# Statistics sums behind each fourth step's first product in place of ahead of it, with variance behind the split and coefficients behind the xl

## The chip, the cores and the metric

The kernel runs on one core of one Trainium2 chip. The metric is the device time of one execution in microseconds (us). A core has TensorE (PE: matmuls; PEld are its weight loads), VectorE (DVE), ScalarE (ACT), GpSimd (POOL) and SyncE (SP, which here only issues transfers). Each engine works through its own list of instructions in the order in which it is written; engines wait for each other by semaphores.

## The reference

The input x has the shape (2, 128, 256, 256): batch, channel, rows, columns. It is normalised in 32 groups of 4 channels, convolved with a separate kernel for each channel that is the product of a row part and a column part, and added back:

```python
def _gn(v, G=32, eps=1e-5):
    g = v.reshape(B_, G, C_ // G, H_, W_)
    m = jnp.mean(g, axis=(2, 3, 4), keepdims=True)
    s = jnp.var(g, axis=(2, 3, 4), keepdims=True)
    return ((g - m) / jnp.sqrt(s + eps)).reshape(v.shape)

def _ssm_kernel(A_re, A_im, C_re, C_im, log_dt, L):
    dtA = dt[:, None] * A
    K = C * (jnp.exp(dtA) - 1.0) / A
    vand = jnp.exp(dtA[:, :, None] * jnp.arange(L, dtype=dtA.real.dtype))
    return 2.0 * jnp.einsum('chn,hnl->chl', K, vand).real

# k1, k2: for rows and columns, forward and backward parts of _ssm_kernel side by side
y = jnp.fft.irfftn(u_f * k_f, s=(P1, P2), axes=(-2, -1))[..., :L1, :L2]
y = y + jnp.einsum('bhxy,ch->bchxy', u, D)
x = x + y      # u = _gn(x)
```

## The kernel before

The convolution is done as matmuls with Toeplitz matrices W, one axis after the other. The work is cut into 128 pairs: pair n is two channels of one image, four pairs make a group of four channels for both images (group g = n // 4), and two pairs make a unit of one image, which is loaded and stored as a block of 1 MB. For each pair:

- ScalarE, `split(n)`: u_sb = x times a coefficient plus a shift (L649), and xh, its float16 part (L656). It needs the group's coefficients u_coef.
- POOL, `low(n)`: xl = u_sb - xh, the float16 rest (L474). `residual(n)`: t_sb = x times t_coef plus a shift, in two instructions (L484).
- TensorE, `first_product(n)`: 24 matmuls of xh and xl with W into z_ps (L782).
- ScalarE, `z_hi(n)`: zh, the float16 part of z_ps (L664). VectorE, `z_lo(n)`: zl, the rest, in two instructions (L962).
- TensorE, `second_product(n)`: 24 matmuls of zh and zl with W into y_ps (L801). It waits for zl and for `results(n - 1)`, which empties y_ps.
- VectorE, `results(n)`: t_sb += y_ps times a factor, in two instructions (L984). SyncE stores it.

The statistics of a group are made some steps ahead: VectorE sums x (`sums(n)`, L949 and L952), ScalarE takes the squares of the means' deviations (`deviation`, L632 to L639), TensorE sums over the partitions by a matmul with ones, float32, in two passes (`both_sums`, L762; the mean of group g and the variance of group g - 1 at once; the last one is `dev_sum`, L754), ScalarE adds epsilon (`variance`, L625), and POOL makes the inverse root and the coefficients in nine small instructions (`newton`, L450 to L466), of which the sixth, L461, completes u_coef.

The Toeplitz rows are not an input: they are made in eight parts of 16 channels each, while the pairs of the part before are being multiplied. This table work stands at fixed steps in each engine's list (`tables(j)`): VectorE reduces angles (L991, L996), ScalarE takes sines and exponentials (L614, L619), POOL multiplies (L431: ang, osc, g_a), TensorE sums the modes (`mode_sums`, L852, which waits for POOL's last g_a) and the factor (`y_factor`, L858), VectorE makes the rows: `rows_out` (L1015, L1017), `rows_high` (L1034, two instructions from SBUF to SBUF) and `rows_low` (L1040), all ahead of that step's z_lo. The second part has a denser table of its own in steps 2 to 14; the third begins in step 0.

What sets the order is a loop over j = 0 to 127 that is written out for each engine; step j issues on TensorE first_product(j + 1) and second_product(j), on ScalarE split(j + 3) and z_hi(j + 1), on POOL low(j + 3) and residual(j + 3), on VectorE z_lo(j + 1) and results(j). No scheduler reorders it. In each fourth step (j = 4, 8, ..., 120) the statistics of group j // 4 + 1 are finished; split(j + 4) is the first that needs them.

Of the kernel before, what the change touches and what calls it, by code (L numbers as in the profile page):

```python
# [18 lines left out]
G = C // GC  # L19
# [32 lines left out]
SPLIT_LEAD = 3  # L52
# [7 lines left out]
def conv_block(nc, x, D, params, coefs, out):  # L60
# [6 lines left out]
    with ctx:  # L67
# [167 lines left out]
        def x_pair(n):  # L235
            c = 2 * (n % 2)
            return x_sb[:, n // 2 % 8, c:c + 2, :]
# [15 lines left out]
        def dev_count(gg):  # L253
            return 2 * gg + 2 if gg < 2 else gg + 4
# [155 lines left out]
        def _(pool):  # L410
# [30 lines left out]
            def newton(gg):  # L441
                q, k = gg % 2, gg % 4
                m, r = negm[:, q, :], u_coef[:, k, 0, :]
                d = d_bc[:, GC * gg:GC * gg + GC].unsqueeze(1).to_broadcast([P, 2, GC])

                def wide(col):
                    return col.unsqueeze(2).to_broadcast([P, 2, GC])

                pool.wait_ge(ve_done, gg + 1)
                pool.tensor_tensor(r0[:, q, :], ve[:, q, :], minus_half[:, :], ALU.pow).then_inc(rec_done, 1)  # L450
                pool.wait_ge(rec_done, gg + 1)
                pool.tensor_tensor(nw[:, q, 0:2], r0[:, q, :], r0[:, q, :], ALU.mult).then_inc(nw_done, 1)
                pool.wait_ge(nw_done, gg * 4 + 1)
                pool.tensor_tensor(nw[:, q, 2:4], nw[:, q, 0:2], ve[:, q, :], ALU.mult).then_inc(nw_done, 1)
                pool.wait_ge(nw_done, gg * 4 + 2)
                pool.tensor_scalar(nw[:, q, 4:6], nw[:, q, 2:4], -0.5 * U_SCALE, 1.5 * U_SCALE, ALU.mult, ALU.add
                                   ).then_inc(nw_done, 1)
                pool.wait_ge(nw_done, gg * 4 + 3)
                pool.tensor_tensor(r, nw[:, q, 4:6], r0[:, q, :], ALU.mult).then_inc(nw_done, 1)
                pool.wait_ge(nw_done, gg * 4 + 4)  # L460
                pool.tensor_tensor(u_coef[:, k, 1, :], r, m, ALU.mult).then_inc(coef_done, 1)  # L461
                pool.tensor_tensor(t_coef[:, k, 0, :, :], d, wide(r), ALU.mult).then_inc(coef_done, 1)
                pool.wait_ge(coef_done, gg * 4 + 2)
                pool.tensor_tensor(t_coef[:, k, 1, :, :], t_coef[:, k, 0, :, :], wide(m), ALU.mult).then_inc(coef_done, 1)
                pool.wait_ge(coef_done, gg * 4 + 3)
                pool.tensor_scalar(t_coef[:, k, 0, :, :], t_coef[:, k, 0, :, :], 1.0, None, ALU.add).then_inc(coef_done, 1)  # L466

            def low(n):
                if n >= PAIRS:
                    return  # L470
                pool.wait_ge(xh_done, n + 1)
                if n >= 4:
                    pool.wait_ge(s1_done, n - 3)
                pool.tensor_tensor(xl[:, n % 4], u_sb[:, n % 4], xh[:, n % 4], ALU.subtract).then_inc(xl_done, 1)  # L474

            def residual(n):
                if n >= PAIRS:
                    return
                U, kk, b = n // 2, n // 4 % 4, n // 2 % 2
                pool.wait_ge(coef_done, 4 * (n // 4) + 4)  # L480
                if U >= 4:
                    pool.wait_ge(stored[U % 4], 16 * (U // 4))
                for c in (2 * (n % 2), 2 * (n % 2) + 1):
                    ins = pool.tensor_scalar(t_sb[:, U % 4, c, :], x_sb[:, U % 8, c, :],  # L484
                                             t_coef[:, kk, 0, b, c:c + 1], t_coef[:, kk, 1, b, c:c + 1],
                                             ALU.mult, ALU.add)
                ins.then_inc(t_done, 1)
# [54 lines left out]
            for j in range(PAIRS):  # L542
                if j == 1:
                    newton(1)
                if j and j % 4 == 0 and j // 4 + 1 < G:
                    newton(j // 4 + 1)
                low(j + SPLIT_LEAD)
                residual(j + SPLIT_LEAD)
                tables(j)

        @block.scalar
        def _(act):
# [68 lines left out]
            def variance(gg):  # L621
                q = gg % 2
                ps = 8 * ((gg + 1) % 2)
                act.wait_ge(stat_ps, dev_count(gg))
                act.activation(ve[:, q, :], st_ps[:, ps + 4:ps + 6], ACT.Identity, bias=eps_gn[:, 0:1]  # L625
                               ).then_inc(ve_done, 1)
# [15 lines left out]
            def split(n):  # L642
                if n >= PAIRS:
                    return
                kk, b = n // 4 % 4, n // 2 % 2
                act.wait_ge(coef_done, 4 * (n // 4) + 1)
                if n >= 4:
                    act.wait_ge(xl_done, n - 3)
                act.activation(u_sb[:, n % 4],  # L649
                               x_pair(n).rearrange("p c (s q t) -> p (c s) t q", s=2, t=2),  # L650
                               ACT.Identity, bias=u_coef[:, kk, 1, b:b + 1], scale=u_coef[:, kk, 0, b:b + 1]
                               ).then_inc(u_done, 1)
                act.wait_ge(u_done, n + 1)
                if n >= 4:
                    act.wait_ge(s1_done, n - 3)
                act.activation(xh[:, n % 4], u_sb[:, n % 4], ACT.Copy).then_inc(xh_done, 1)  # L656

            def z_hi(n):
                if n >= PAIRS:
                    return  # L660
                act.wait_ge(s1_done, n + 1)
                if n >= 2:
                    act.wait_ge(s2_done, 2 * n - 2)
                act.activation(zh[:, n % 2], z_ps[:, n % 2].rearrange("p i (a r t) -> p (i a) t r", a=2, t=2)  # L664
                               [:, :, ::-1, ::-1], ACT.Copy, scale=Z_SCALE).then_inc(zh_done, 1)
# [49 lines left out]
            unit_squares(3)  # L715
            group_squares(1)
            for j in range(PAIRS):
                if j and j % 4 == 0 and j // 4 + 1 < G:
                    variance(j // 4 + 1)
                if j == 1:  # L720

                    z_hi(j + 1)
                    split(j + SPLIT_LEAD)
                else:
                    split(j + SPLIT_LEAD)
                    z_hi(j + 1)
                if j == 0:
                    variance(1)
                if j == 2:
                    deviation(2)  # L730
                if j and j % 4 == 0 and j // 4 + 2 < G:
                    deviation(j // 4 + 2)
                tables(j)

        @block.tensor
        def _(pe):
# [28 lines left out]
            def first_product(n):  # L765
                if n >= PAIRS:
                    return
                g = n // 4
                if n >= 2 and n % 4 == 0:
                    pe.wait_ge(w_loaded[g % 2], 16 * ((g + 1) // 2))  # L770
                pe.wait_ge(xl_done, n + 1)
                if n >= 2:
                    pe.wait_ge(zl_done, n - 1)
                for i in range(2):
                    row = 4 * (2 * (n % 2) + i)
                    if n < 2:
                        pe.wait_ge(w_first[n][i], 16)
                    for t in range(2):
                        n_mm = 0
                        for s in range(2):  # L780
                            for u, half in ((xh, 0), (xh, 1), (xl, 0)):
                                ins = pe.matmul(z_ps[:, n % 2, i, L * t:L * t + L], u[:, n % 4, 2 * i + s, t, :],  # L782
                                                W[:, g % 2, row + half, s:s + L], start=n_mm == 0, stop=n_mm == 5)
                                n_mm += 1
                ins.then_inc(s1_done, 1)
# [131 lines left out]
            keep_clock_up(2)  # L917
            first_product(0)
            for j in range(PAIRS):
                if j and j % 4 == 0 and j // 4 + 1 < G:  # L920
                    if j // 4 + 2 < G:
                        both_sums(j // 4 + 2)
                    else:
                        dev_sum(j // 4 + 1)
                first_product(j + 1)
                if j == 0:
                    dev_sum(1)
                tables(j)
                second_product(j)
                if j == 1:  # L930
                    mean_sum(2)
# [324 lines left out]
```

## Time and profile before

| what | value |
|---|---|
| device time, median of 3 runs | 739.09 us (739.08 to 739.09) |
| the profiled execution: device time, span | 739.07 us, 737.3 us |
| TensorE busy | 715.8 us, 97% of the span |
| POOL busy | 635.2 us, 86% |
| VectorE busy | 596.0 us, 81% |
| ScalarE busy | 529.6 us, 72% |
| granted TensorE clock, mean | 0.995 |

The span reaches from the first to the last instruction; the device time is 1.77 us more. Busy shares are averages over the whole span, which has an opening, in which the first parts of the table are made, and a long even stretch.

### The profile page before, as it was taken

Reading aid. Unit: us, or ns where it says so; the run is one execution under the profiler, and the core shown is the slowest. Engines: PE = TensorE matmul, PEld = TensorE weight load, DVE = VectorE, ACT = ScalarE, POOL = GpSimd, SP = SyncE. Lnnn points to the kernel's source line nnn. Section 1 sums busy time; section 2 is a strip of 40 time slices with the busy share of each in tenths; the row PEclk is TensorE's granted clock in tenths of the full one; section 3 lists DMA queues with packets and bytes.
Section 4 is the critical chain, followed back from the end, with each engine's and each line's share of the span. In section 5 each row is a group of like instructions: output and inputs, shape, how many; then the busy total and the mean of one; then the engine's idle time right before and its main releaser. Section 6 shows DMA issues by size and latency. Waiting matters only on the chain.

```text
span 737.3 us, 17626 instructions
## 1 busy us (share of the span) xinstructions
PE 715.8 (97%) x6826; PEld 630.1 (85%) x6826; DVE 596.0 (81%) x1037; ACT 529.6 (72%) x669; POOL 635.2 (86%) x779
## 2 busy tenths in 40 slices
PE   4898999999999999999999999999999999999998
PEld 3777888888888888888888888888888888888887
DVE  8985999789977798878987799777997877775545
ACT  6888779676777778766896767777777667676651
POOL 2399999999989998999989999899989987877770
PEclk9899999999999999999999999999999999999999
DMA  8574787976777876877778867778758788645343
GB/s 310 193 209 143 219 271 239 299 238 228 243 261 257 266 227 214 282 245 246 248 248 251 249 224 244 267 244 282 217 200 291 244 264 248 227 160 168 123 135 148
DMA packets 135762, 170.93 MB, mean 232 GB/s; under 512 B 3200, under 2 KB 69760, under 8 KB 135680
## 3 DMA queue, kind: packets, MB, share of 16 engines
q1 hardware_dynamic: 135680, 169.82, 70.7%
q8 instruction: 54, 0.88, 0.5%
q14 instruction: 28, 0.23, 0.1%
HBM read 101.39 MB, written 67.63 MB: 229 GB/s over the span
## 4 chain that ended last, share of the span: by engine, by line
PE 88%; POOL 7%; ACT 2%; issue 2%; DVE 1%; DMA 0%; POOLq 0%
PE y_ps L801 43%; PE z_ps L782 42%; POOL xl L474 2%; POOL t_sb L484 2%; PE gen_ps L852 1%; POOL ang L431 1%; ACT u_sb L563 1%; PE st_ps L762 0%; PE p_turn L829 0%; POOL g_a L431 0%; PE z_ps L801 0%; DMA a_in<-in_params 0%; POOL osc L431 0%; PE p_kturn L829 0%; ACT osc L614 0%
## 5 line engine op out<-in xcount | busy, mean ns | idle before, releaser
L782 PE MATMUL z_ps<-W,xh 128*128 128x256 f16 x2048 | 344.3, 273 | 2.5 <-POOL xl L474 1.7
L801 PE MATMUL y_ps<-W,zh 128*128 128x256 f16 x2032 | 342.9, 273 | 1.0 <-DVE t_sb L984 1.0
L474 POOL TENSOR_TENSOR xl<-u_sb,xh 128x1024 f16<-128x1024 f32 x128 | 273.6, 2138 | 35.1 <-ACT xh L656 32.2
L782 PE MATMUL z_ps<-W,xl 128*128 128x256 f16 x1024 | 278.5, 272 | 0.0
L801 PE MATMUL y_ps<-W,zl 128*128 128x256 f16 x1016 | 275.3, 271 | 0.0
L962 DVE SCALAR_TENSOR_TENSOR zl<-z_ps,zh 128x512 f16<-128x512 f32 x256 | 164.5, 684 | 129.0 <-ACT zh L664 128.8
L664 ACT ACTIVATE zh<-z_ps 128x1024 f16<-128x1024 f32 x128 | 130.8, 1022 | 129.6 <-PE z_ps L782 127.6
L782 PEld LDWEIGHTS z_ps<-W,xh 128*128 128x128 f16 x2048 | 198.8, 98 | 28.4 <-POOL xl L474 2.0
L801 PEld LDWEIGHTS y_ps<-W,zh 128*128 128x128 f16 x2032 | 194.8, 96 | 29.1 <-issue 1.0
L484 POOL TENSOR_SCALAR t_sb<-x_sb,t_coef 128x512 f32<-128x512 f32 x256 | 204.7, 809 | 0.0
L984 DVE SCALAR_TENSOR_TENSOR t_sb<-y_ps,y_bc,t_sb 128x512 f32<-128x512 f32 x254 | 177.9, 741 | 0.7 <-PE y_ps L801 0.7
L649 ACT ACTIVATE u_sb<-x_sb,u_coef 128x1024 f32<-128x1024 f32 x128 | 170.9, 1335 | 6.5 <-POOL u_coef L461 6.5
L949 DVE BATCH_NORM_STATS2 bst<-x_sb 128x6 f32<-128x512 f32 x240 | 152.7, 678 | 0.0
L656 ACT ACTIVATE xh<-u_sb 128x1024 f16<-128x1024 f32 x128 | 135.3, 1057 | 4.1
L801 PEld LDWEIGHTS y_ps<-W,zl 128*128 128x128 f16 x1016 | 100.8, 99 | 12.6
L782 PEld LDWEIGHTS z_ps<-W,xl 128*128 128x128 f16 x1024 | 100.7, 98 | 12.3
L450 POOL TENSOR_TENSOR r<-ve,minus_half 128x2 f32<-128x2 f32 x32 | 23.2, 726 | 22.8 <-ACT ve L625 22.8
L625 ACT ACTIVATE ve<-st_ps,eps_gn 128x2 f32<-128x2 f32 x32 | 8.4, 262 | 47.0 <-PE st_ps L762 45.2
L431 POOL TENSOR_TENSOR ang<-turned,steps 128x512 f32<-128x512 f32 (+1 forms) x42 | 37.6, 904 | 0.0
L996 DVE SCALAR_TENSOR_TENSOR osc<-osc,ang 128x512 f32<-128x512 f32 (+1 forms) x21 | 23.0, 1103 | 0.0
L431 POOL TENSOR_TENSOR osc<-osc,ang 128x512 f32<-128x512 f32 (+1 forms) x21 | 22.9, 1093 | 0.0
L991 DVE TENSOR_SCALAR osc<-ang,phase 128x512 f32<-128x512 f32 (+1 forms) x21 | 22.1, 1083 | 0.0
(160 smaller groups left out, 369.5 us busy)
## 6 DMA issues: line engine op xcount, KB each, us to landing
x_sb<-in_x SPq DMA_DIRECT2D x64, 1024.0 KB, 6.1
out<-t_sb SPq DMA_DIRECT2D x63, 1024.0 KB, 5.4
W<-v_rows SPq DMA_DIRECT2D x31, 1032.0 KB, 8.3
W<-v_rows SPq DMA_DIRECT2D x8, 129.0 KB, 3.8
g_b<-osc SPq DMA_DIRECT2D x12, 64.0 KB, 4.1
v_rows<-v SPq DMA_DIRECT2D x32, 16.0 KB
out<-t_sb SPq DMA_DIRECT2D x1, 512.0 KB, 2.7
out<-t_sb SPq DMA_DIRECT2D x2, 256.0 KB, 2.3
```

The costliest lines, as they stand in the source:

```text
L431: return pool.tensor_tensor(out, a, b, op)
L450: pool.tensor_tensor(r0[:, q, :], ve[:, q, :], minus_half[:, :], ALU.pow).then_inc(rec_done, 1)
L474: pool.tensor_tensor(xl[:, n % 4], u_sb[:, n % 4], xh[:, n % 4], ALU.subtract).then_inc(xl_done, 1)
L484: ins = pool.tensor_scalar(t_sb[:, U % 4, c, :], x_sb[:, U % 8, c, :], t_coef[:, kk, 0, b, c:c + 1], t_coef[:, kk, 1, b, c:c + 1], ALU.mul ...
L649: act.activation(u_sb[:, n % 4], x_pair(n).rearrange("p c (s q t) -> p (c s) t q", s=2, t=2), ACT.Identity, bias=u_coef[:, kk, 1, b:b + 1] ...
L656: act.activation(xh[:, n % 4], u_sb[:, n % 4], ACT.Copy).then_inc(xh_done, 1)
L664: act.activation(zh[:, n % 2], z_ps[:, n % 2].rearrange("p i (a r t) -> p (i a) t r", a=2, t=2) [:, :, ::-1, ::-1], ACT.Copy, scale=Z_SCAL ...
L782: ins = pe.matmul(z_ps[:, n % 2, i, L * t:L * t + L], u[:, n % 4, 2 * i + s, t, :], W[:, g % 2, row + half, s:s + L], start=n_mm == 0, sto ...
L801: ins = pe.matmul(second_out(n, i, s), z[:, n % 2, 2 * i + t, s, :], W[:, w, row + half, t:t + L], start=n_mm == 0, stop=n_mm == 5)
L949: dve.bn_stats(bst[:, q, u, c + i, :], x_sb[:, U % 8, c + i, :]).then_inc(bn_done, 1)
L962: ins = dve.scalar_tensor_tensor(zl[:, k, :, s, :], z_v[:, :, 1 - s, ::-1], Z_SCALE, zh[:, k, :, s, :], ALU.mult, ALU.subtract)
L984: dve.scalar_tensor_tensor(t_v, y_v, y_bc[:, ch + i:ch + i + 1], t_v, ALU.mult, ALU.add).then_inc(y_done, 1)
```

## The change

On all three engines code moves within step j, for j = 4, 8, ..., 120; what is computed stays the same, and so do the waits. On TensorE the sums go behind first_product(j + 1). On ScalarE variance, which waits for the sums, goes behind split(j + 3) and ahead of z_hi(j + 1). On POOL newton, which waits for variance, goes behind low(j + 3) and ahead of residual(j + 3).

```diff
@@ gpsimd
             for j in range(PAIRS):
                 if j == 1:
                     newton(1)
+                low(j + SPLIT_LEAD)
                 if j and j % 4 == 0 and j // 4 + 1 < G:
                     newton(j // 4 + 1)
-                low(j + SPLIT_LEAD)
                 residual(j + SPLIT_LEAD)
                 tables(j)
@@ scalar
             for j in range(PAIRS):
-                if j and j % 4 == 0 and j // 4 + 1 < G:
-                    variance(j // 4 + 1)
                 if j == 1:
                     z_hi(j + 1)
                     split(j + SPLIT_LEAD)
                 else:
                     split(j + SPLIT_LEAD)
+                    if j and j % 4 == 0 and j // 4 + 1 < G:
+                        variance(j // 4 + 1)
                     z_hi(j + 1)
@@ tensor
             for j in range(PAIRS):
+                first_product(j + 1)
+
                 if j and j % 4 == 0 and j // 4 + 1 < G:
                     if j // 4 + 2 < G:
                         both_sums(j // 4 + 2)
                     else:
                         dev_sum(j // 4 + 1)
-                first_product(j + 1)
                 if j == 0:
                     dev_sum(1)
                 tables(j)
```

POOL's list in step 12, before (ang is the table work of step 11; r to t_coef are newton(4); xl is low(15), the t_sb behind it residual(15)):

```order
L431 TENSOR_TENSOR ang<-turned,steps 128x512
L450 TENSOR_TENSOR r<-ve,minus_half 128x2
L452 TENSOR_TENSOR nw<-r 128x2
L454 TENSOR_TENSOR nw<-nw,ve 128x2
L456 TENSOR_SCALAR nw<-nw 128x2
L459 TENSOR_TENSOR u_coef<-nw,r 128x2
L461 TENSOR_TENSOR u_coef<-u_coef,negm 128x2
L462 TENSOR_TENSOR t_coef<-d_bc,u_coef 128x8
L464 TENSOR_TENSOR t_coef<-t_coef,negm 128x8
L466 TENSOR_SCALAR t_coef<-t_coef 128x8
L474 TENSOR_TENSOR xl<-u_sb,xh 128x1024
L484 TENSOR_SCALAR t_sb<-x_sb,t_coef 128x512 x2
```

The same place of POOL's list with the change:

```order
L431 TENSOR_TENSOR ang<-turned,steps 128x512
L474 TENSOR_TENSOR xl<-u_sb,xh 128x1024
L450 TENSOR_TENSOR r<-ve,minus_half 128x2
L452 TENSOR_TENSOR nw<-r 128x2
L454 TENSOR_TENSOR nw<-nw,ve 128x2
L456 TENSOR_SCALAR nw<-nw 128x2
L459 TENSOR_TENSOR u_coef<-nw,r 128x2
L461 TENSOR_TENSOR u_coef<-u_coef,negm 128x2
L462 TENSOR_TENSOR t_coef<-d_bc,u_coef 128x8
L464 TENSOR_TENSOR t_coef<-t_coef,negm 128x8
L466 TENSOR_SCALAR t_coef<-t_coef 128x8
L484 TENSOR_SCALAR t_sb<-x_sb,t_coef 128x512 x2
```

The xl of low(15) now stands directly behind ang, and all nine instructions of newton(4) behind it; residual(15) stays where it was.

ScalarE's list in step 8, before (ve is variance(3), u_sb and xh are split(11), zh is z_hi(9), the last u_sb is split(12)):

```order
L625 ACTIVATE ve<-st_ps,eps_gn 128x2
L649 ACTIVATE u_sb<-x_sb,u_coef 128x1024
L656 ACTIVATE xh<-u_sb 128x1024
L664 ACTIVATE zh<-z_ps 128x1024
L632 ACTIVATE negm<-st_ps 128x2
L635 ACTIVATE sq<-st,negm 128x1 x2
L639 ACTIVATE st<-sq,st 128x1 x2
L649 ACTIVATE u_sb<-x_sb,u_coef 128x1024
```

The same place with the change:

```order
L649 ACTIVATE u_sb<-x_sb,u_coef 128x1024
L656 ACTIVATE xh<-u_sb 128x1024
L625 ACTIVATE ve<-st_ps,eps_gn 128x2
L664 ACTIVATE zh<-z_ps 128x1024
L632 ACTIVATE negm<-st_ps 128x2
L635 ACTIVATE sq<-st,negm 128x1 x2
L639 ACTIVATE st<-sq,st 128x1 x2
L649 ACTIVATE u_sb<-x_sb,u_coef 128x1024
```

The wait for the sums now stands behind split(11) and directly ahead of z_hi(9).

## Rows read from the trace of the kernel before

**Rows 1.** The page, part 4: share of the chain that ended last, by engine.
```profile
PE 88%; POOL 7%; ACT 2%; issue 2%; DVE 1%; DMA 0%; POOLq 0%
```

**Rows 2.** Busy us of PE, PEld, DVE, ACT, POOL; then clock, DMA share, GB/s.
```profile
56.00:103.00 47.00, 43.21 (x387) 36.84 (x386) 37.82 (x59) 35.50 (x49) 45.76 (x55) 1.00 0.64 199
103.00:150.00 47.00, 47.00 (x484) 41.71 (x485) 38.89 (x69) 37.04 (x46) 45.84 (x54) 1.00 0.85 272
```

**Rows 3.** Waits of TensorE, 37 to 104 us: total us, times, longest.
```profile
PE z_ps L782 <- POOL xl L474: 1.7, 2, 1.2
```

**Rows 4.** The chain in order of time, from 102 us: start, us, what.
```profile
102.96 1.10 PE gen_ps L852 x64
...
109.45 2.65 PE y_ps L801 x24
112.09 0.12 PE st_ps L762 x2
...
120.15 0.14 PE gen_ps L858 x2
```

**Rows 5.** Timeline of POOL, steps 8 and 11 to 12: start, us, instruction.
```profile
94.49 0.72 POOL L450 TENSOR_TENSOR r<-ve,minus_half 128x2 f32<-128x2 f32 x1
...
97.34 2.13 POOL L474 TENSOR_TENSOR xl<-u_sb,xh 128x1024 f16<-128x1024 f32 x1
...
113.70 1.54 POOL L484 TENSOR_SCALAR t_sb<-x_sb,t_coef 128x512 f32<-128x512 f32 x2
115.19 1.06 POOL L431 TENSOR_TENSOR ang<-turned,steps 128x512 f32<-128x512 f32 x1
116.20 0.79 POOL L450 TENSOR_TENSOR r<-ve,minus_half 128x2 f32<-128x2 f32 x1
```

**Rows 6.** Timeline of ScalarE, step 9: split(12) and z_hi(10).
```profile
96.63 1.33 ACT L649 ACTIVATE u_sb<-x_sb,u_coef 128x1024 f32<-128x1024 f32 x1 [3.78 <-POOL u_coef L461]
...
98.96 1.01 ACT L664 ACTIVATE zh<-z_ps 128x1024 f16<-128x1024 f32 x1
```

**Rows 7.** Timeline of VectorE and TensorE; L1034's row has min/median/max in ns.
```profile
72.02 1.29 DVE L962 SCALAR_TENSOR_TENSOR zl<-z_ps,zh 128x512 f16<-128x512 f32 x2 [2.90 <-ACT zh L664]
...
74.11 0.38 PE L801 MATMUL y_ps<-W,zh 128*128 128x256 f16 x2 [0.53 <-DVE t_sb L984]
...
103.99 0.39 PE L801 MATMUL y_ps<-W,zh 128*128 128x256 f16 x2
...
105.04 1.29 DVE L962 SCALAR_TENSOR_TENSOR zl<-z_ps,zh 128x512 f16<-128x512 f32 x2 [1.24 <-ACT zh L664]
...
L1034 DVE TENSOR_SCALAR v<-krow,rl x16: 340/355/1779, 30.7 to 628.3; 128x256 f16<-128x256 f32 x16
...
114.62 2.04 DVE L1034 TENSOR_SCALAR v<-krow,rl 128x256 f16<-128x256 f32 x2
...
117.52 1.28 DVE L962 SCALAR_TENSOR_TENSOR zl<-z_ps,zh 128x512 f16<-128x512 f32 x2
...
120.13 0.39 PE L801 MATMUL y_ps<-W,zh 128*128 128x256 f16 x2
```

**Rows 8.** Timeline of ScalarE, POOL, VectorE and TensorE, steps 72 to 74.
```profile
435.43 0.26 ACT L625 ACTIVATE ve<-st_ps,eps_gn 128x2 f32<-128x2 f32 x1 [1.75 <-PE st_ps L762]
...
436.56 0.72 POOL L450 TENSOR_TENSOR r<-ve,minus_half 128x2 f32<-128x2 f32 x1
...
439.36 0.68 DVE L996 SCALAR_TENSOR_TENSOR osc<-osc,ang 128x512 f32<-128x512 f32 x1
...
440.11 1.32 ACT L649 ACTIVATE u_sb<-x_sb,u_coef 128x1024 f32<-128x1024 f32 x1
...
443.37 1.02 ACT L664 ACTIVATE zh<-z_ps 128x1024 f16<-128x1024 f32 x1 [0.85 <-PE z_ps L782]
...
446.35 1.27 DVE L962 SCALAR_TENSOR_TENSOR zl<-z_ps,zh 128x512 f16<-128x512 f32 x2
...
449.60 0.38 PE L801 MATMUL y_ps<-W,zh 128*128 128x256 f16 x2
```

## The prediction

> **What bounds the kernel now.** I read the page first: the chain that ended last is TensorE for 88% and GpSimd (POOL) for 7% of the span [rows 1]. Then the chain in order of time: from 102.96 us on it holds TensorE alone, product behind product, up to the last results [rows 4]. Then the waits of TensorE and the busy time by stretches: what TensorE still waits for lies before 104 us, and there POOL is the full engine, 45.76 of 47.00 us busy between 56 and 103, against 43.21 for TensorE; in the next 47 us TensorE is busy for all of it and POOL still for 45.84 [rows 2, 3]. So there are two stages. In the opening (up to about step 10) POOL sets the pace, since it has both the steps' own work and the table work of the second part; behind it TensorE runs without a gap, and only a new wait of TensorE or a shorter stream can move the end.
>
> I write first(n) and second(n) for the two products of pair n. Step j issues first(j+1) and second(j), and a product takes 2.65 us.
>
> **The sums on TensorE.** In 30 steps the two passes of the sums move from ahead of first(j+1) to behind it. Nothing is added or removed. Ahead of a first product they cost 0.12 us of the chain. The nearest row for the new place is the factor product of L858, also float32 with the ones, which already stands between a first and a second product: 0.14 us, and it is wider (32 columns) [rows 4]. 28 of the 30 lie in the gapless stretch, so the bounds are 28 x 0.02 = 0.6 us more and, if the sums vanished between the products, 28 x 0.12 = 3.4 us less. I take 0, since L858 shows a cost in that very place.
>
> **Later by one product.** The variance on ScalarE waited for the sums at the head of the step; now they end 2.65 us later, and split(j+3) goes first, in the time in which ScalarE sat idle. What stands behind variance is z_hi(j+1). It waits for first(j+1) anyway, and then for the sums (0.14) and variance (0.26): at most 0.40 us later. Its margin: second(j+1) starts two products, 5.29 us, after the end of first(j+1). Before it come z_hi, 1.01 us [rows 6], and from z_lo's start to the second product's start 2.09 us (72.02 to 74.11, a place where TensorE really waited for results, so this is the shortest way) [rows 7]. That is 3.1, margin 2.2. No cost, and if the cover were gone, 0.4 us each.
>
> **The gapless steps.** On POOL, low(j+3) now runs ahead of newton, which waits for variance and then still has nine instructions. low costs 2.13 us [rows 5], so newton starts 2.14 later (the next start behind a low) and the coefficients land 2.14 later, unless POOL has to wait for variance, which comes 2.65 later. Who waits for them is split(j+4) on ScalarE, and behind it z_hi(j+2). Step 72 has the least room [rows 8]. Newton starts at 436.56 and split(76) at 440.11. From newton's start to a split that waits for it are 2.14 (94.49 to 96.63 [rows 5, 6]), so 1.41 are spare. Variance would end at 435.43 + 0.26 + 2.65 = 438.34; low ends at 436.56 + 2.14 = 438.70; so newton doesn't wait, and split(76) starts at 440.84, 0.73 late. z_hi(74) comes 2.33 behind the start of a split (96.63 to 98.96): 443.17, and it had to wait for TensorE until 443.37. So nothing moves. The unknown is that VectorE table work can slow newton's small instructions, at this place by two operations of up to 0.68 us each, 1.4 together; then z_hi(74) is 1.2 late at most. z_lo(74) started at 446.35, second(74) at 449.60: 446.35 + 2.09 = 448.44, so 1.16 are spare. Still no cost, or a few hundredths. residual(j+3) keeps its place behind both, and SyncE's queue keeps its order; its loads wait for residual of a block that is needed sixteen steps later.
>
> **The opening, no gain.** TensorE waits 1.7 us for xl in two places [rows 3]; one of them is first(11), where low(11) stood behind newton(3). Low first takes 2.85 off it. But the mode sums behind first(11) wait for POOL's last sum of g_a, and that comes after newton(3), low(11) and residual(11) in either order, on an engine that has no idle time to give: the mode sums still start at 102.96, second(10) still not before 104. The gain is overtaken.
>
> **The opening, the loss.** Here newton started when POOL was free, long after variance, so all that follows it is 2.14 later at once:
> - Step 8: newton(3) 94.49 to 96.63. split(12), which already waited 3.78 us for it, starts at 98.77 in place of 96.63 [rows 5, 6].
> - ScalarE works without a pause from there: z_hi(10) 98.96 to 101.10. z_lo(10) then starts behind it at 102.14, second(10) 2.09 later at 104.23, against 103.99 before [rows 7]: only 0.24 lost, since TensorE had stood at the mode sums.
> - VectorE: z_lo(11), which waited for ScalarE, 105.04 to 107.18, and from there it has work up to the v rows of L1034, which begin at 114.62: now about 116.7 [rows 7].
> - At 114.62 L1034 met POOL: two of them took 2.04 us, where one normally takes 0.355 and the longest took 1.779. The first ended just after POOL's ang did (115.19 + 1.06 = 116.25), and newton(4) with its small instructions came next and let it pass. With the change low(15), 2.14 us long, stands in newton(4)'s place, from 116.20 to 118.34. L1034 arrives inside it and is held until 118.34: 2.09 later than before.
> - z_lo(13) then starts at 117.52 + 2.09 = 119.61 and second(13) at 121.70 in place of 120.13 [rows 7]: **1.57 us**.
>
> Behind this TensorE is 1.57 us late against ScalarE and VectorE, which catch up in the next steps, and nothing later takes it back, since the rest is gapless. The sum is made against the profiled execution: 739.07 (span 737.30 and 1.77 around it), 0.02 under the median of 739.09. 739.07 + 0 + 0 + 1.57 = **740.6 us**, 0.21% more.
>
> How long a held VectorE instruction waits is the weak spot. The row: at 114.62 POOL was in t_sb, which ended at 115.24; L1034 did not pass there but only behind the next POOL instruction, ang. Held over one instruction more, the first of newton(4), it would lose 0.8 us more here: 741.4, the upper end of this term; the lower end is 0.24, if it is not held at all. The Trainium skill, page "SBUF — State Buffer", section "Who interferes with whom", says that VectorE and GpSimd share one pair of ports, that whichever starts first keeps it for the whole instruction, and that the other is blocked until that ends. By that rule L1034 passes at 118.34, the sum stays 740.6; the trace agrees that it is blocked, but the 1.779 us show it held over two instructions, not one.
>
> **Rivals.**
> - Not slower: VectorE gets past POOL. If L1034 is not held in low(15) (it comes before 116.2, or passes between ang and low), second(13) is late only by what second(10) was: 0.24, or 0.9 if VectorE's 0.68 us table work slows newton(3). 739.3 to 740.0. For it: a shift of ScalarE below 1.5 us would do. Against it: the shift is 2.14 by rows, and ang held L1034 already. Chance 0.24.
> - A wait in the gapless steps. If u_coef comes more than about 1.4 us later than I reckon at steps like 72 (each 16 steps, seven of them), second(j+2) waits; half a us each gives 3.5 more, 742 to 744.5. For it: POOL is 45.84 of 47 busy early on. Against: the 1.16 spare just take the worst that I could add. Chance 0.10.
> - Faster: the sums vanish between the products, 3.4 less, 737.3 with the loss. Against it stands L858. Chance 0.05.
> - The forecast: 0.61, its own range 740.3 to 741.4, astride the bound.
>
> **How the numbers follow.** 0.2% of the time, 1.5 us, is about what a measurement of this kernel can tell from no change; the bound above is 740.57. Of the forecast's 0.61 I put 0.37 above it and 0.24 below, since 1.57 barely passes 1.5. Slower: 0.37 + 0.10 = 0.47. Same: 0.24 + 0.24 = 0.48. Faster: 0.05. The range leaves out the faster case, most of the gapless waits and the very edges: 739.2 to 742.0.
>
> **What would show it.** In the changed profile: sums between L782 and L801 at the same 0.12 to 0.14; r of newton directly behind xl; u_sb of split(12) near 98.8, L1034 starting near 116.7 with more than 1 us, second(13) near 121.7 with TensorE idle before it for VectorE; from there no idle time of TensorE. Wrong if L1034 is short there, if TensorE waits after 130 us, if the mode sums start well away from 103, or if the sums cost nothing.

## The result and the profile after

The changed kernel takes 740.65 us (median of 12 runs, 740.63 to 741.09), the kernel before 739.10 us (12 runs beside it): a ratio of 1.0019, 95% interval 1.0011 to 1.0027. That is 1.55 us slower. The forecast was 740.6.

The profiled execution after took 740.65 us with a span of 738.8. Its busy times and the shares of the chain that ended last:

```profile
span 738.8 us, 17626 instructions
PE 716.5 (97%) x6826; PEld 630.6 (85%) x6826; DVE 599.1 (81%) x1037; ACT 528.0 (71%) x669; POOL 632.0 (86%) x779
PE 84%; POOL 8%; DVE 3%; ACT 2%; issue 2%; DMA 0%; POOLq 0%; ACTq 0%; DVEq 0%
```

Busy times hardly move; TensorE's share of the chain falls from 88 to 84% [rows 1], since the chain now runs over POOL, ScalarE and VectorE up to 121.69 us, where before it was TensorE alone from 102.96 on [rows 4]. On VectorE the lines are numbered one higher than before from here on (L1034 of the forecast is L1035).

The instructions of TensorE that waited in the changed kernel, by its timeline from 102.9 us on:

```profile
102.95 1.10 PE L852 MATMUL gen_ps<-g_a,osc 128*32 128x16 f32 x64 [0.33 <-POOL g_a L431]
104.62 0.38 PE L801 MATMUL y_ps<-W,zh 128*128 128x256 f16 x2 [0.56 <-DVE t_sb L985]
121.69 0.38 PE L801 MATMUL y_ps<-W,zh 128*128 128x256 f16 x2 [0.78 <-DVE t_sb L985]
```

The mode sums stand where they stood (102.95, before 102.96). The third row is second(13): 121.69, before 120.13, so 1.56 us later [rows 7]. It is the last row on which TensorE waited. Far behind it, second(123) starts 1.56 later too (the first row is of the changed kernel, the second of the kernel before):

```profile
714.50 0.38 PE L801 MATMUL y_ps<-W,zh 128*128 128x256 f16 x2
...
712.94 0.38 PE L801 MATMUL y_ps<-W,zh 128*128 128x256 f16 x2
```

So all of the loss lies ahead of 121.69 us and nothing behind it adds or gives back. POOL and VectorE just ahead of that place, by their timelines:

```profile
113.72 1.53 POOL L484 TENSOR_SCALAR t_sb<-x_sb,t_coef 128x512 f32<-128x512 f32 x2
115.21 1.05 POOL L431 TENSOR_TENSOR ang<-turned,steps 128x512 f32<-128x512 f32 x1
116.22 2.13 POOL L474 TENSOR_TENSOR xl<-u_sb,xh 128x1024 f16<-128x1024 f32 x1
118.30 0.77 POOL L450 TENSOR_TENSOR r<-ve,minus_half 128x2 f32<-128x2 f32 x1
...
116.97 1.79 DVE L1035 TENSOR_SCALAR v<-krow,rl 128x256 f16<-128x256 f32 x2
118.68 0.87 DVE L1041 SCALAR_TENSOR_TENSOR v<-krow,rl,v 128x256 f16<-128x256 f32 x2
119.61 1.27 DVE L963 SCALAR_TENSOR_TENSOR zl<-z_ps,zh 128x512 f16<-128x512 f32 x2
```

The two v rows start at 116.97, inside low(15) on POOL (116.22 to 118.35), and take 1.79 us. Their end, 118.76, is 0.41 behind that of POOL's xl, about one normal length (0.355). z_lo(13) starts at 119.61 and second(13) 2.08 behind it.

### The profile page after: what moved, and what is told of

Its sections match the earlier page's. It is cut to its first block, busy times and chain, and to the rows that moved or that the text cites. A ratio compares the mean times of both kernels' runs of the same rounds, so it can differ in the third digit from the quotient of the medians.

```text
span 738.8 us, 17626 instructions
## 1 busy us (share of the span) xinstructions
PE 716.5 (97%) x6826; PEld 630.6 (85%) x6826; DVE 599.1 (81%) x1037; ACT 528.0 (71%) x669; POOL 632.0 (86%) x779
## 4 chain that ended last, share of the span: by engine, by line
PE 84%; POOL 8%; DVE 3%; ACT 2%; issue 2%; DMA 0%; POOLq 0%; ACTq 0%; DVEq 0%
PE y_ps L801 41%; PE z_ps L782 40%; POOL xl L474 3%; POOL t_sb L484 2%; POOL ang L431 1%; PE gen_ps L852 1%; ACT u_sb L563 1%; ACT u_sb L649 1%; DVE t_sb L985 0%; DVE zl L963 0%; PE st_ps L762 0%; PE p_turn L829 0%; PE z_ps L801 0%; POOL osc L431 0%; DVE bst L950 0%
## 5 line engine op out<-in xcount | busy, mean ns | idle before, releaser
L649 ACT ACTIVATE u_sb<-x_sb,u_coef 128x1024 f32<-128x1024 f32 x128 | 171.4, 1339 | 23.7 <-POOL u_coef L461 23.7
L782 PEld LDWEIGHTS z_ps<-W,xl 128*128 128x128 f16 x1024 | 100.7, 98 | 12.3
L450 POOL TENSOR_TENSOR r<-ve,minus_half 128x2 f32<-128x2 f32 x32 | 24.7, 771 | 15.7 <-ACT ve L625 15.7
L992 DVE TENSOR_SCALAR osc<-ang,phase 128x512 f32<-128x512 f32 (+1 forms) x21 | 22.1, 1085 | 0.0
```

The lines of the kernel that those rows point to most:

```text
L649: act.activation(u_sb[:, n % 4], x_pair(n).rearrange("p c (s q t) -> p (c s) t q", s=2, t=2), ACT.Identity, bias=u_coef[:, kk, 1, b:b + 1] ...
```

## The experiments

All eight start from the kernel before or from the changed one. Each ratio is to the kernel before, timed beside it.

**Only POOL's part of the change**, made on the kernel before.

```diff
+                low(j + SPLIT_LEAD)
                 if j and j % 4 == 0 and j // 4 + 1 < G:
                     newton(j // 4 + 1)
-                low(j + SPLIT_LEAD)
```

> Only POOL's part of the change: low(j+3) ahead of newton; sums and variance stay at the head of the step. My theory (the loss comes from newton's delay by one low in steps 8 and 12, where POOL was behind): split(12) starts near 99.2 us as with the whole change, low(15) stands at 116.2, second(13) starts near 121.7, time 740.6 us. Rival (the loss comes from the sums and the variance, which end 2.65 us later): second(13) near 120.1, time 739.1.

Measured: 743.63 us (742.07 to 745.43) against 738.95, ratio 1.0064 (1.0047 to 1.0081). The opening came as expected: second(13) 122.02, 1.89 later, some 0.35 of it since the whole stream began later here (mode sums at 103.31). The total did not. The profiled execution, 745.43 us, has two later waits of TensorE, 1.70 us each (269.08 and 530.65). The first of them, with VectorE and POOL ahead of it, by their timelines:

```profile
269.08 0.38 PE L801 MATMUL y_ps<-W,zh 128*128 128x256 f16 x2 [1.70 <-DVE t_sb L984]
...
261.78 4.97 DVE L991 TENSOR_SCALAR osc<-ang,phase 128x256 f32<-128x256 f32 x2
...
261.85 0.73 POOL L431 TENSOR_TENSOR g_a<-g_a,g_b 128x256 f32<-128x256 f32 x1
262.52 1.06 POOL L431 TENSOR_TENSOR ang<-turned,steps 128x512 f32<-128x512 f32 x1
263.53 2.14 POOL L474 TENSOR_TENSOR xl<-u_sb,xh 128x1024 f16<-128x1024 f32 x1
265.64 2.00 POOL L484 TENSOR_SCALAR t_sb<-x_sb,t_coef 128x512 f32<-128x512 f32 x2
```

Two table instructions of VectorE arrive just as POOL begins g_a, ang and xl without a pause, and they end at 266.75, 1.1 behind xl; the first of them alone takes 4.05. What puts the engines out of step no run tests. The totals show that split waits 71.2 us for u_coef in all (6.5 before, 23.7 with the whole change), with variance still ahead of split on ScalarE and coefficients later by a low. TensorE falls behind the kernel before in six places: 1.89 us at second(13), 1.86 and 1.85 at the two late waits, and 0.25 or 0.26 at three products more (203.24, 378.15 and 464.81). Together that is about the 6.3 us by which this span is longer.

**Only the sums and the variance** (the changed kernel with POOL's list as before).

```diff
-                low(j + SPLIT_LEAD)
                 if j and j % 4 == 0 and j // 4 + 1 < G:
                     newton(j // 4 + 1)
+                low(j + SPLIT_LEAD)
```

> Only the parts on TensorE and ScalarE: sums behind first(j+1), variance behind split(j+3); POOL keeps newton ahead of low. My theory: in the opening POOL is behind, so newton(3) still starts at 94.5 and newton(4) at 116.2, second(13) near 120.1, time 739.1 us; in the even stretch newton now waits about 2 us for variance with low behind it, which eats into the 4 us or more between xl and its first product, but reaches TensorE nowhere. Rival (the later variance costs): 740.6 us or more, with waits of TensorE for xl in each fourth step.

Measured: 749.30 us (748.80 to 750.52) against 738.95, ratio 1.0138 (1.0121 to 1.0155), ten us slower where nothing was expected. The opening is as before (second(13) 120.03). The waits by groups (us in total, times, longest):

```profile
PE y_ps L801 <- DVE t_sb L985: 10.1, 8, 1.9
...
POOL r L450 <- ACT ve L625: 60.3, 23, 13.5
```

Five of TensorE's waits come late, at 180.57, 269.00, 357.33, 445.72 and 535.74, 1.79 to 1.88 us each, 9.2 together. In the profiled execution, which took 750.52 us, 1.64 us more came by second(73): behind the fourth wait, from 446 to 449 us, the granted clock was 0.51, the lower of its two levels (1.2 and 2.4 GHz), after TensorE had stood for 1.85 us up to 445.72; behind the other four waits it did not fall. The fourth wait, with VectorE and POOL ahead of it, by the timelines:

```profile
445.72 0.38 PE L801 MATMUL y_ps<-W,zh 128*128 128x256 f16 x2 [1.85 <-DVE t_sb L985]
...
438.28 5.11 DVE L992 TENSOR_SCALAR osc<-ang,phase 128x256 f32<-128x256 f32 x2
...
438.46 0.71 POOL L431 TENSOR_TENSOR g_a<-g_a,g_b 128x256 f32<-128x256 f32 x1
439.14 1.04 POOL L431 TENSOR_TENSOR ang<-turned,steps 128x512 f32<-128x512 f32 x1
440.15 2.12 POOL L474 TENSOR_TENSOR xl<-u_sb,xh 128x1024 f16<-128x1024 f32 x1
442.26 2.01 POOL L484 TENSOR_SCALAR t_sb<-x_sb,t_coef 128x512 f32<-128x512 f32 x2
```

And that VectorE instruction in the view of groups, one shape apart (count, busy us in all, mean ns, idle before):

```profile
L992 DVE TENSOR_SCALAR osc<-ang,phase 128x256 f32<-128x256 f32 x7 | 24.6, 3513 | 0.0
```

It is the same picture as in the experiment before, five times; of the 5.11 us the first of the two instructions takes 4.19. In all, L992 of this shape takes 24.6 us; with the whole change it takes 12.4 and in the kernel before 12.3. In the kernel before, at the same step, VectorE comes to this instruction when POOL is already inside that xl:

```profile
432.44 2.57 DVE L991 TENSOR_SCALAR osc<-ang,phase 128x256 f32<-128x256 f32 x2
...
431.80 2.13 POOL L474 TENSOR_TENSOR xl<-u_sb,xh 128x1024 f16<-128x1024 f32 x1
```

VectorE gets through at the same place in both, behind xl. The difference is that POOL is 2.5 us later against VectorE: the instruction comes 1.87 us ahead of xl's start in place of 0.64 behind it, so it is held over g_a and ang as well. An explanation that fits is that newton stands ahead of low and now waits for a variance that comes one product later, so POOL stands still (60.3 us for variance, before 22.8) and falls behind. The last experiment tests it.

**The whole change, but POOL's old order in step 12 only.** This puts newton(4) back behind ang, where the v rows of VectorE pass.

```diff
-                low(j + SPLIT_LEAD)
+                first = j in (12,)
+                if not first:
+                    low(j + SPLIT_LEAD)
                 if j and j % 4 == 0 and j // 4 + 1 < G:
                     newton(j // 4 + 1)
+                if first:
+                    low(j + SPLIT_LEAD)
```

> The whole change, but in step 12 alone POOL keeps newton(4) ahead of low(15). My theory (L1034's rows are held by low(15)): the v rows of L1035 begin near 117.0 as with the change, but meet newton's small instructions and take about 0.7 us in place of 1.79; second(13) is then late only by what second(10) is, 0.6 us: near 120.8, time 739.7 us. Rival (VectorE is simply late and POOL holds nothing): second(13) at 121.7, time 740.65.

Measured: 739.67 us against 738.95, ratio 1.0010 (1.0000 to 1.0019). VectorE's v rows, newton(4)'s first instruction and second(13), by the timelines:

```profile
116.90 0.62 DVE L1039 TENSOR_SCALAR v<-krow,rl 128x256 f16<-128x256 f32 x2
...
116.11 0.72 POOL L450 TENSOR_TENSOR r<-ve,minus_half 128x2 f32<-128x2 f32 x1
...
120.69 0.39 PE L805 MATMUL y_ps<-W,zh 128*128 128x256 f16 x2
```

The v rows arrive at the same time as in the changed kernel (116.90 against 116.97) but take 0.62 in place of 1.79, and second(13) has no wait. It is 0.56 later than before, all of which it brings along from second(10) (104.56, 0.57 later than 103.99).

**The same for step 8 only**, so that split(12) and VectorE are not late, while low(15) stays ahead of newton(4).

```diff
-                first = j in (12,)
+                first = j in (8,)
```

> The whole change, but in step 8 alone POOL keeps newton(3) ahead of low(11); step 12 stays changed. split(12) is then on time, and the v rows of L1039 begin near 114.7 us, in POOL's t_sb, with ang and then low(15) behind it without a gap. Theory A (a VectorE instruction stays held until a run of POOL's large instructions ends, here at 118.3): v rows of about 4 us, second(13) near 121.7, time 740.6 us, although nothing is late any more. Theory B (held by the instruction in flight alone): v rows under 1.5 us, second(13) near 120.1, time 739.1 us.

Measured: 740.72 us (740.17 to 741.21) against 739.14, ratio 1.0021 (1.0012 to 1.0030): theory A's number. VectorE's v rows, POOL beside them, and second(13):

```profile
114.78 4.11 DVE L1039 TENSOR_SCALAR v<-krow,rl 128x256 f16<-128x256 f32 x2
...
113.87 1.51 POOL L484 TENSOR_SCALAR t_sb<-x_sb,t_coef 128x512 f32<-128x512 f32 x2
115.35 1.04 POOL L431 TENSOR_TENSOR ang<-turned,steps 128x512 f32<-128x512 f32 x1
116.36 2.12 POOL L474 TENSOR_TENSOR xl<-u_sb,xh 128x1024 f16<-128x1024 f32 x1
118.44 0.77 POOL L450 TENSOR_TENSOR r<-ve,minus_half 128x2 f32<-128x2 f32 x1
...
121.82 0.38 PE L805 MATMUL y_ps<-W,zh 128*128 128x256 f16 x2 [1.37 <-DVE t_sb L989]
```

The v rows come at 114.78, in time, and get through no sooner: they stand over the rest of t_sb, over ang and over low(15), and pass when newton begins. So the late start of the v rows was not needed for the loss; what stands in newton(4)'s place decides.

**POOL's old order in steps 4, 8 and 12**, the rest changed.

```diff
-                first = j in (12,)
+                first = j in (4, 8, 12)
```

> The whole change, but in steps 4, 8 and 12 POOL keeps newton ahead of low; from step 16 on all is as changed. My theory (the even stretch costs nothing): second(13) near 120.1, no wait of TensorE behind it, time 739.1 us. Rival (part of the loss is in the 27 later groups, a few hundredths each): between 739.5 and 740.6 us.

Measured: 739.18 us against 738.95, ratio 1.0004 (0.9995 to 1.0013). second(13) stands at 120.31, and behind the mode sums TensorE waits nowhere longer than 0.1 us. The v rows come at the same time as in the experiment before, but with newton(4) behind ang again:

```profile
114.80 2.01 DVE L1039 TENSOR_SCALAR v<-krow,rl 128x256 f16<-128x256 f32 x2
```

They take 2.01 us in place of 4.11 and pass behind ang, as in the kernel before. The loss hangs on the first three places of 30.

**A gain in the opening?** Both kernels wait at the mode sums for POOL's last g_a. Here residual(10) and residual(14) go behind newton and low of steps 8 and 12, the table work of step 8 ahead of residual(10) and residual(11); once on the kernel before, once with the whole change. The edit is to POOL's loop, behind newton and low.

```diff
-                residual(j + SPLIT_LEAD)
-                tables(j)
+                if j == 8:
+                    tables(j)
+                if j in (8, 12):
+                    residual(j + SPLIT_LEAD - 1)
+                if j not in (7, 11):
+                    residual(j + SPLIT_LEAD)
+                if j != 8:
+                    tables(j)
```

> The kernel before, with two moves on POOL in the opening alone: residual(10) and residual(14) go behind newton and low of steps 8 and 12, and in step 8 the last sums of g_a go ahead of the residuals. If newton's place among POOL's large instructions and POOL's g_a set the opening: newton(3) starts near 92.3, split(12) near 94.5, the mode sums start near 101.5 without a wait for g_a, second(13) near 118.7, time 737.7 us. Rival (other waits take the place): 739 us.

> The whole change with the same two moves of residual. newton(3) then starts near 94.5 behind low(11), as early as before the change; low(15) ends near 116.9 in place of 118.3. My theory (the loss is newton's lateness in steps 8 and 12 and the hold by low(15)): split(12) near 96.6, v rows held until 116.9, second(13) near 120.3, time 739.2 us. Rival (the changed order costs by itself): 740.6 us.

Measured on the kernel before: 738.73 us against 739.14, ratio 0.9995 (0.9987 to 1.0004), not to be told from no change: the rival's number, not the 737.7 of the expectation. second(13) came to 119.08, 1.05 earlier, and the wait for g_a was gone; but one wait appeared that neither kernel has:

```profile
178.34 0.38 PE L807 MATMUL y_ps<-W,zh 128*128 128x256 f16 x2 [0.55 <-DVE t_sb L990]
```

Measured with the whole change: 738.95 us against 739.14, ratio 0.9996 (0.9987 to 1.0005); second(13) 120.00, no wait behind 92.16. The v rows still pass only behind low(15), but that one now ends at 116.11. This takes back what the change cost, and shows no gain over the kernel before.

**Is it POOL's standing still?** The sums and variance moved, newton ahead of low as before, but with residual(j + 3), which needs neither, ahead of newton from step 16 on, to fill the time in which POOL waited for variance.

```diff
+                if j >= 16 and j % 4 == 0:
+                    residual(j + SPLIT_LEAD)
                 if j and j % 4 == 0 and j // 4 + 1 < G:
                     newton(j // 4 + 1)
                 low(j + SPLIT_LEAD)
-                residual(j + SPLIT_LEAD)
+                if j < 16 or j % 4:
+                    residual(j + SPLIT_LEAD)
```

> Sums and variance moved as in the change, newton ahead of low as before, but from step 16 on residual(j+3) goes ahead of newton in each fourth step, into the time in which POOL waited for variance. If the 10 us of the kernel with sums and variance alone come from POOL's wait for variance, which puts POOL behind and VectorE's table work with it: POOL's waits for variance fall from 60 us to under 25, the five waits of 1.8 us of TensorE are gone, time 739.1 us. Rival (the later variance itself costs): near 749 us.

Measured: 740.17 us (740.13 to 740.56) against 739.14, ratio 1.0013 (1.0004 to 1.0022). POOL's wait for variance, in the view of waits:

```profile
POOL r L450 <- ACT ve L628: 37.5, 22, 14.0
```

The held VectorE group of the second experiment, here L995:

```profile
L995 DVE TENSOR_SCALAR osc<-ang,phase 128x256 f32<-128x256 f32 x7 | 15.8, 2261 | 0.0
```

The wait falls from 60.3 to 37.5 us (under 25 was expected) and the held group from 24.6 to 15.8; at the five places of TensorE's late waits, second(24), (40), (56), (72) and (88), it now loses 0.21 to 0.23 us each, where the second experiment lost 1.93 to 2.02. So most of the ten us of the second experiment hung on POOL's standing still. The 1.1 us that stay are these five steps: second(13) is at 120.09, and second(123) at 714.03 is 1.09 later than before.

## Why the prediction was right, step by step

- **The sums in the new place**, taken at no change: right. In the chain in order of time (start, us) they take 0.12 us behind a first product, as ahead of one before [rows 4], and the even stretch is neither longer nor shorter (1.56 late at both ends):

```profile
135.07 2.64 PE z_ps L782 x24
137.71 0.12 PE st_ps L762 x2
137.83 2.67 PE y_ps L801 x24
```

- **Later by one product**: right. In step 72 z_hi(73) starts at 439.79; 1.56 of general lateness taken off, that is 0.14 later than the 438.09 of before, where the forecast allowed 0.40. It costs nothing.
- **No gain in the opening**: right, the mode sums at 102.95. But the forecast followed the late newton from step 8 on only, and step 4 has one too: newton(2) starts at 73.59 in place of 71.50, split(8) at 75.73 in place of 73.65, and TensorE waits at second(6) (the first row is after, the second before):

```profile
81.19 0.38 PE L801 MATMUL y_ps<-W,zh 128*128 128x256 f16 x2 [1.21 <-DVE t_sb L985]
...
79.83 0.38 PE L801 MATMUL y_ps<-W,zh 128*128 128x256 f16 x2
```

  The same wait stands in the experiments with step 8 or step 12 put back, and not in the one with steps 4, 8 and 12. These 1.36 us cost nothing, since TensorE had waits ahead of second(10) to lose: before, 0.28 at 90.98, 0.46 at 99.53 and 0.61 at the mode sums, of which 0.33 at the mode sums is left. The forecast had no term for it and was lucky that it vanished. Where residual(10) moved and g_a came earlier, second(13) came 1.05 earlier.
- **The opening's loss, 1.57**: right in place and size, 1.56. Its last links came to the hundredth (z_lo(13) 119.61; second(13) 121.69 against 121.70). The step that carried the doubt, v rows held by low(15) and let go at its end, is shown twice: with newton back in its place at step 12 they take 0.62 us and the wait of second(13) is gone; with step 8 put back instead the loss stays. The second of these also shows that the lateness of the v rows, which the forecast worked out link by link, was not needed: the first rival took it that v rows that come before 116.2 would get past low(15), and those that came at 114.78 did not. In both runs the hold ends with low(15) (118.35 and 118.48), and so the size came out to the hundredth although the lateness ahead of it did not.
- **split(12)**: mis-sized. The forecast had newton(3) 2.14 later and nothing else, 98.77. The rows after:

```profile
99.17 1.32 ACT L649 ACTIVATE u_sb<-x_sb,u_coef 128x1024 f32<-128x1024 f32 x1 [4.83 <-POOL u_coef L461]
...
97.91 0.63 DVE L997 SCALAR_TENSOR_TENSOR osc<-osc,ang 128x512 f32<-128x512 f32 x1
...
97.97 0.62 POOL L456 TENSOR_SCALAR nw<-nw 128x2 f32<-128x2 f32 x1
```

  One of newton's small instructions lay under a VectorE instruction and took 0.62 in place of 0.19 or 0.20. So second(10) lost 0.63, not 0.24. The first rival had named this as its own upper end (0.9); in the forecast it was left out, and it did no harm, because the hold at 116.97 to 118.35 absorbs it. Without the hold it is the whole loss (0.56 in the third experiment, 739.67: inside the rival's 739.3 to 740.0).
- **The gapless steps at no cost**: right for the whole change, with less to spare than reckoned. At step 72 split(76) starts at 443.27; 1.56 of general lateness taken off, that is 441.71, where the forecast said 440.84: newton(19) started 0.41 later than reckoned (440.67, where 438.70 + 1.56 is 440.26), and from there to the split it took 2.60 us in place of 2.14, with VectorE's operations beside it. z_hi(74) was due by TensorE at 443.37 + 1.56 = 444.93 and came 0.69 late, and z_lo(74) + 2.09 = 450.49 against a start of second(74) at 451.16, so 0.67 are left of the 1.16. No wait, and the second rival did not occur. The rows after, by the timelines:

```profile
440.67 0.83 POOL L450 TENSOR_TENSOR r<-ve,minus_half 128x2 f32<-128x2 f32 x1
...
443.27 1.36 ACT L649 ACTIVATE u_sb<-x_sb,u_coef 128x1024 f32<-128x1024 f32 x1 [1.38 <-POOL u_coef L461]
445.62 1.01 ACT L664 ACTIVATE zh<-z_ps 128x1024 f16<-128x1024 f32 x1
...
448.40 1.27 DVE L963 SCALAR_TENSOR_TENSOR zl<-z_ps,zh 128x512 f16<-128x512 f32 x2
...
451.16 0.38 PE L801 MATMUL y_ps<-W,zh 128*128 128x256 f16 x2
```

- **Where the reasoning stopped short**: the forecast and the first two expectations took the three moves as terms that add up. They do not. POOL's move alone costs 4.7 us, the other two alone 10.35, all three 1.55. Variance behind split lets xh and so low(j+3) go on; low ahead of newton gives POOL work while variance is still to come. Either without the other leaves an engine standing: ScalarE waits 71.2 us for u_coef in the first experiment, POOL 60.3 us for variance in the second. That POOL's standing makes most of the loss is tested for the second (the last experiment); for the first it is not.
- **The chances**: the ratio, 1.0019, lies just under the 0.2% that the forecast took for the least that can be told, and its interval (1.0011 to 1.0027) on both sides of it. So the record doesn't settle between its "slower" (0.47) and its "same" (0.48); that the change costs something is clear.

## What to carry to other kernels

When a wait is moved later, look at what stands ahead of it on every engine that waits: a reordering on three engines can be nearly free where two of its three parts alone cost 1.4%. On an engine that is nearly full, a few places in its list can be the only ones where a neighbour gets through (here newton's small instructions, and t_sb behind xl); before such a place is moved, or the engine made late, see what of the neighbour's is due there. A loss behind which the bounding engine runs without a gap stays to the end, so three places out of thirty can decide.

## What the runs showed of the hardware

A VectorE instruction from SBUF to SBUF that meets POOL can be held far longer than one POOL instruction: two v rows, of 0.355 us each where nothing holds them, took 4.11 us across the rest of a t_sb, a whole ang and a whole xl, and two table instructions 4.97 and 5.11 us across g_a, ang and xl (4.19 of the 5.11 the first of the two). They got through when newton's small instructions followed, or during the t_sb behind xl. The Trainium skill, page "SBUF — State Buffer", section "Who interferes with whom", has the other engine blocked until the instruction that came first has ended. The changed kernel can't tell, since low(15) was both the instruction in flight and the last large one; the row of step 8's experiment differs from the Trainium skill: by that rule those v rows would have passed at 115.38, the end of t_sb, and they passed behind 118.48, the end of xl. Which POOL instructions let VectorE in, and why, these runs don't settle. In the other direction a two-input VectorE instruction of 0.63 us held a 0.20 us instruction of newton for 0.62, which agrees with the same section of the Trainium skill (a VectorE instruction with two inputs in SBUF contends with POOL's reads).
